# First layer's end rearranged, and head weights squared by pairs in the attention layer

### What is the reference?

```python
# layer 0, its end: 64 hyperedges, PAIRS = 32 steps of two
g = einsum('bne,benf->bnf', coefs1, elu(beta * h + (1 - beta) * agg))
industry = einsum('nm,bmf->bnf', adj / deg, x @ W_ind)
pair = stack([industry, g], axis=2)
coefs2 = softmax(tanh(pair @ fcW + fcb) @ av, axis=-1)   # over the two
x = x + einsum('bnk,bnkf->bnf', coefs2, pair)
# layer 1: 8 heads; per head, with hn = relu(layernorm(x))
h = hn @ Wh                       # h h^T = hn (Wh Wh^T) hn^T
s = where(h @ h.T * adj == 0, -1e16, h @ h.T * adj)
head = softmax(s) @ h + bh
```

### What does the change do?

In layer 0 the degrees are summed in every second step and not in every third, the industry scores are made by half in steps 22 and 25 of the loop (tanh by ScalarE one step later), and half of their negative part of the difference in step 28. The last of the 32 additions goes from GpSimd to VectorE. One mask moves into the loop. The tail after the last fold is cut into two column parts with banks of their own, and the mixing is rewritten as 0.5 (tanh + 1)(g - ind) + ind. The head weights are no longer turned and squared in layer 0: pair 0 is done in the opening of layer 1, between and before its two keep-busy products and with ScalarE's copy out ahead of the square root of the norm, pairs 1 to 3 in the first six tiles of head 0.

```diff
-            for s in range(PAIRS):
+            for s in range(PAIRS - 1):
                 pool.wait_ge(S["ex_done"], s + 1)
                 nc.gpsimd.tensor_tensor(r[s % 4][:], r[s % 4][:], ex[s % 2][:], ALU.add).then_inc(S["t_done"], 1)
...
-                if s == PAIRS:
-
-                    after("zc_done", PAIRS)
+                if s in (INVERT + 5, INVERT + 8):
+
+                    q = (s - INVERT - 5) // 3
                     after("ind")
-                    for rows, c in zip(rows_of, halves):
-                        last = scores(ps_a[:, c], rows, ind)
-                    last.then_inc(S["si"], 1)
-
-                    for weights in others[:1]:
-                        weights.turn(pe, ident, ps_b)
-                if s == PAIRS + LAG:
-                    after("si_out")
-                    for weights in others[:1]:
-                        weights.square(pe, ps_a, other_t)
+                    after("si_out", q) if q else None
+                    scores(ps_c[:, halves[1]], rows_of[q], ind).then_inc(S["si"], 1)
+                if s == INVERT + 11:
+                    after("si_out", 2)
+                    minus(0)
...
+            after("u_done", PAIRS)
+            minus(1)
+            for part, c in enumerate(quarters):
+                after("g", part + 1)
+                for q, rows in enumerate(rows_of):
+                    last = nc.tensor.matmul((ps_a, ps_b)[part][:, HALF * q:HALF * q + 2 * P], fcw[rows], g_t[rows, c],
+                                            start=True, stop=True)
+                last.then_inc(S["sg"], 1)
+            for part, c in enumerate(quarters):
+                after("sg_out", part + 1)
+                each_half(diff[part], av_rep[:, 0:F],
+                          [tg[:, 2 * P * (2 * part + q):2 * P * (2 * part + q + 1)] for q in range(2)],
+                          start=False, stop=True).then_inc(S["diff"], 1)
...
+                if n == PAIRS - 2:
+                    after("ex_done", PAIRS)
+                    tt(r[(PAIRS - 1) % 4][:], r[(PAIRS - 1) % 4][:], ex[(PAIRS - 1) % 2][:], ALU.add)\
+                        .then_inc(S["t_last"], 1)
...
-                if s % 3 == 1 and 1 <= s <= 22:
-                    degree(s // 3)
+                if s % 2 == 1 and s < 2 * NT:
+                    degree(s // 2)
...
+                if s in (INVERT + 6, INVERT + 9):
+                    q = (s - INVERT - 6) // 3
+                    after("si", q + 1)
+                    fn(ti[:, halves[q]], ps_c[:, halves[1]], ACT.Tanh, bias=fcb_col[:, 0:1]).then_inc(S["si_out"], 1)
...
+    def turn(self, pe, ident, pair, to):
         pe.wait_ge(self.heads_in, 32)
+        if pair >= 3:
+            pe.wait_ge(self.g_ready, pair - 1)
+        for c in range(2):
+            last = self.nc.tensor.transpose(to[:, c * P:(c + 1) * P], self.ww[:, 2 * pair + c, :], ident[:])
         last.then_inc(self.turned, 1)
 
+    def untie(self, act, pair, src):
+        act.wait_ge(self.turned, pair + 1)
+        if pair:
+            act.wait_ge(self.squared, pair)
+        self.nc.scalar.activation(self.w_t[:], src[:, 0:2 * P], ACT.Copy).then_inc(self.untied, 1)
+
+    def square(self, pe, pair, to):
+        pe.wait_ge(self.untied, pair + 1)
+        for c in range(2):
+            w = self.w_t[:, c * P:(c + 1) * P]
+            last = self.nc.tensor.matmul(to[:, (2 + c) * P:(3 + c) * P], w, w, start=True, stop=True)
         last.then_inc(self.squared, 1)
 
+    def keep(self, act, pair, src):
+        act.wait_ge(self.squared, pair + 1)
+        self.nc.scalar.activation(self.g[:, 2 * pair:2 * pair + 2, :],
+                                  src[:, 2 * P:4 * P].rearrange("p (h c) -> p h c", c=P), ACT.Copy)\
             .then_inc(self.g_ready, 1)
... layer 1, TensorE: in unit(h), behind the scores and the turn of tile i
+                    if h == 0 and i < 6:
+                        pair = 1 + i // 2
+                        weights.square(pe, pair, banks[pair % 2]) if i % 2 else weights.turn(pe, ident, pair, banks[pair % 2])
... and at the opening
-            pe.wait_ge(weights.g_ready, 1)
-            for q in range(2):
-                nc.tensor.matmul(banks[q], ident[:], ww[:, 0:4, :].rearrange("p h d -> p (h d)"), start=True, stop=True)
+            weights.turn(pe, ident, 0, at.ps_turn[0])
+            nc.tensor.matmul(banks[0], ident[:], ww[:, 0:4, :].rearrange("p h d -> p (h d)"), start=True, stop=True)
+            weights.square(pe, 0, at.ps_turn[0])
+            nc.tensor.matmul(banks[1], ident[:], ww[:, 0:4, :].rearrange("p h d -> p (h d)"), start=True, stop=True)
... layer 1, ScalarE
-            norm.on_scalar(act, hx)
+            weights.untie(act, 0, at.ps_turn[0])
+            norm.on_scalar(act, hx, lambda: weights.keep(act, 0, at.ps_turn[0]))
...
                     at.act_exp(act, h, i)
+                    if h == 0 and i < 6:
+                        pair = 1 + i // 2
+                        weights.keep(act, pair, banks[pair % 2]) if i % 2 else weights.untie(act, pair, banks[pair % 2])
... LayerNorm.on_scalar, ahead of its square root
+        if meanwhile:
+            meanwhile()
```

More of the change, by code:

```diff
@@ L40, in layer0 @@
     LAG = 3
+    INVERT = 17
     ps_a, ps_b, ps_c, ps_d = (ctx.enter_context(nc.psum_tensor(f"l0_ps_{n}", [P, N], F32)) for n in "abcd")
@@ L73, in layer0 @@
     h_n = zc[1][:, 0:NT * (F + 1)].rearrange("p (k f) -> p k f", f=F + 1)
-    scrap = other_t = beta[:]
-    tg, ti = zc
+    scrap, ti, tg = beta[:], share, zc[0]
+    quarters = [slice(part * 2 * P, (part + 1) * 2 * P) for part in range(2)]
+    diff, mixed_in = (ps_c[:, HALF:HALF + 2 * P], ps_d[:, 0:2 * P]), (ps_d[:, HALF:HALF + 2 * P], ps_c[:, 0:2 * P])
     g_t, mix, res, base = (t[:, halves[0]] for t in (r[2], r[0], r[1], u[0]))
@@ L90, in layer0 @@
              "turned untied_act untied_dve ind_raw ind_out degrees floored inverted inv_row ind "
-             "b_in zc_done r_done ex_done t_done c_in u_done folded "
-             "si si_out g d sg sg_out diff wt base dw res res_t added ones_set")
+             "b_in zc_done r_done ex_done t_done t_last c_in u_done folded "
+             "si si_out g d sg sg_out diff wt dw res res_t added ones_set")
     S = {n: nc.alloc_semaphore(f"l0_{n}") for n in names.split()}
@@ L204, in industry, with minus @@
                     last.then_inc(S["ind_raw"], 1)
+            def minus(part):
+                each_half(diff[part], av_neg[:, 0:F], [ti[:, 2 * P * (2 * q + part):2 * P * (2 * q + part + 1)] for q in range(2)],
+                          start=True, stop=False)
             def b_in(s):
@@ L304, in _ @@
                     industry(s - LAG)
-                if s == PAIRS - LAG:
+                if s == INVERT + 2:
                     after("ind_out")
@@ L344, in _ @@
                 for k in (2 * part, 2 * part + 1):
-                    last = nc.tensor.transpose(ps_b[:, part * HALF + (k % 2) * P:part * HALF + (k % 2 + 1) * P],
+                    last = nc.tensor.transpose(mixed_in[part][:, (k % 2) * P:(k % 2 + 1) * P],
                                                res[:, k * P:(k + 1) * P], ident[:])
@@ L471, in _ @@
                     zc_step(s)
-                if s == PAIRS - LAG - 2:
+                if s == INVERT:
                     after("degrees", NT)
@@ L476, in _ @@
                     nc.vector.reciprocal(deg[:, 2, :], deg[:, 1, :]).then_inc(S["inverted"], 1)
-                if s == PAIRS - LAG + 1:
+                if s == INVERT + 3:
                     after("inv_row")
@@ L480, in _ @@
                 n = s - LAG
-                after("t_done", n + 1)
+                if s == PAIRS:
+                    mask_of(5)
+                if n == PAIRS - 2:
+                    after("ex_done", PAIRS)
+                    tt(r[(PAIRS - 1) % 4][:], r[(PAIRS - 1) % 4][:], ex[(PAIRS - 1) % 2][:], ALU.add)\
+                        .then_inc(S["t_last"], 1)
+                after("t_done", n + 1) if n < PAIRS - 1 else after("t_last")
                 if n >= 2:
@@ L488, in _ @@
             after("folded", PAIRS)
[L489 to L496, removed]
-                mask_of(k)
[L498 to L502, removed]
+            for part, c in enumerate(quarters):
+                stt(out=g_t[:, c], in0=ps_c[:, c], scalar=-1.0, in1=hlin[:, c], op0=ALU.add, op1=ALU.add)\
+                    .then_inc(S["g"], 1)
+            for part, c in enumerate(quarters):
+                after("g", part + 1)
+                tt(base[:, c], g_t[:, c], ind[:, c], ALU.subtract).then_inc(S["d"], 1)
+            for k in range(6, NT):
+                mask_of(k)
+            for part, c in enumerate(quarters):
+                after("d", part + 1)
+                after("wt", part + 1)
+                stt(out=res[:, c], in0=mix[:, c], scalar=1.0, in1=base[:, c], op0=ALU.add, op1=ALU.mult)\
+                    .then_inc(S["dw"], 1)
                 after("dw", part + 1)
```

(40 more changed lines are left out.)

### What does the profiler show before the change?

The page is one execution under the profiler, slowest core; times in us unless marked ns, Lnnn a source line. Parts: engine busy times, 40 slices in busy tenths (PEclk is TensorE's granted clock), DMA queues, the critical chain, the costliest instruction groups (busy, mean ns, idle before and its releaser), DMA issues. The chain is left out here.

```text
span 457.6 us, 7841 instructions; the slowest of 8 cores (452.9 to 457.6 us)
## 1 busy us (share of the span) xinstructions
PE 388.1 (85%) x3030; PEld 193.3 (42%) x3030; DVE 314.8 (69%) x571; ACT 303.5 (66%) x465; POOL 160.0 (35%) x134
## 2 busy tenths in 40 slices
PE   7566899898995788999999999999997879587683
PEld 6454334333341244444444444444442444364452
DVE  4477888999937697666666776767523855784683
ACT  5354888999843597676767685858543845964881
POOL 3200688999952164333334342424300001000000
PEclk9867799999997999999999999999999998798798
DMA  5760000000000000000000000000000000000001
GB/s 126 251 130 5 0 2 0 0 0 1 0 3 1 0 1 1 1 1 1 2 1 1 0 2 1 1 1 0 1 2 1 1 1 0 1 1 1 2 1 23
DMA packets 9316, 6.56 MB, mean 14 GB/s; under 512 B 7104, under 2 KB 8256, under 8 KB 9280
## 3 DMA queue, kind: packets, MB, share of 16 engines
q1 hardware_dynamic: 9280, 6.07, 5.2%
HBM read 5.81 MB, written 0.26 MB: 13 GB/s over the span
## 5 line engine op out<-in xcount | busy, mean ns | idle before, releaser
L647 DVE CUSTOM_DVE_ANT_0 l_prob<-l_ps_score,mask 128x1024 f32<-128x1024 f32 x72 | 87.9, 1223 | 52.8 <-PE l_ps_score L853 52.1
L665 POOL TENSOR_SCALAR l_prob<-l_prob,l_rowinv 128x1024 f32<-128x1024 f32 x64 | 71.6, 1119 | 113.7 <-DVE l_rowinv L661 113.6
L654 ACT ACTIVATE l_prob<-l_prob,l_negmax 128x1024 f32<-128x1024 f32 x72 | 82.8, 1150 | 18.5 <-DVE l_negmax L647 18.5
L160 POOL TENSOR_TENSOR l_r<-l_r,l_ex 128x1024 f32<-128x1024 f32 x32 | 75.9, 2388 | 36.0 <-ACT l_ex L537 35.9
L853 PE MATMUL l_ps_score<-y,xt 64*128 64x512 f32 x256 | 71.0, 631 | 1.5 <-DVE y L984 1.0
L687 ACT ACTIVATE l_pt<-l_ps_turn 128x512 f32<-128x512 f32 x72 | 43.0, 598 | 42.0 <-PE l_ps_turn L675 41.5
L675 PEld LDWEIGHTS l_ps_turn<-ident,l_prob 64*128 64x128 f32 x1152 | 46.5, 138 | 53.1 <-issue 45.4
L675 PE MATMUL l_ps_turn<-ident,l_prob 64*128 64x64 f32 x1152 | 48.8, 224 | 9.3 <-DVE l_pt L694 8.7
L702 PE MATMUL l_ps_z<-l_pt,twin 128*64 128x512 f32 x224 | 56.6, 608 | 0.0
L694 DVE COPY l_pt<-l_ps_turn 128x512 f32<-128x512 f32 x72 | 48.5, 674 | 7.8 <-PE l_ps_turn L675 7.8
L531 ACT ACTIVATE l_r<-l_zc,l_nagg 128x1024 f32<-128x1024 f32 x32 | 36.6, 1145 | 15.6 <-DVE l_zc L371 15.6
(11 more groups left out here) (303 smaller groups left out, 556.3 us busy)
## 6 DMA issues: line engine op xcount, KB each, us to landing
pairs<-in_adj_dram SPq DMA_DIRECT2D x4, 1024.0 KB, 15.2
l_ww<-in_L_gnn_Wh_dram SPq DMA_DIRECT2D x2, 256.0 KB, 16.5
x<-in_x_dram SPq DMA_DIRECT2D x1, 256.0 KB, 3.2
l_r<-in_L_gnn_H_dram SPq DMA_DIRECT2D x1, 256.0 KB, 3.6
l_wo<-in_L_gnn_W_out_dram SPq DMA_DIRECT2D x1, 256.0 KB, 15.2
out_dram<-x SPq DMA_DIRECT2D x1, 256.0 KB, 2.6
l_w_in<-in_L_gnn_W_dram SPq DMA_DIRECT2D x2, 32.0 KB, 2.7
l_fcw<-in_L_gnn_fcW_dram SPq DMA_DIRECT2D x2, 32.0 KB, 6.3
```

Of the source, the lines that this page charges most:

```text
L160: nc.gpsimd.tensor_tensor(r[s % 4][:], r[s % 4][:], ex[s % 2][:], ALU.add).then_inc(S["t_done"], 1)
L647: self.nc.vector.tensor_tensor_reduce(out=self.prob[i % 4][:], in0=score, in1=mask, scale=-1.0, scalar=3.0e38, op0=ALU.add, op1=ALU.min, a ...
L654: self.nc.scalar.activation(self.prob[i % 4][:], self.prob[i % 4][:], ACT.Exp, bias=self.negmax[:, c], scale=-1.0, accum_out=self.rowsum[: ...
L665: self.nc.gpsimd.tensor_scalar(self.prob[i % 4][:], self.prob[i % 4][:], self.rowinv[:, i % 4:i % 4 + 1], 1.0, ALU.mult, ALU.mult).then_in ...
```

### What were the times without the change?

| | |
|---|---|
| median of 3 runs | 459.72 us |
| profiled execution, its own time | 459.65 us |
| span of its slowest core (core 2) | 457.6 us |
| spans of the 8 cores | 452.9 to 457.6 us |
| TensorE / VectorE / ScalarE / GpSimd busy | 85% / 69% / 66% / 35% |

### What was expected?

The first layer's short serial end and the attention layer's start were taken to decide: -2.65 -2.0 +0.4 +1.5 +4.0 = +1.25 us, giving 461.0 us, 8 times in 10 between 457.2 and 463.5.

### Faster or slower?

New time over old: 1.0075, so slower.

With the change the kernel takes 462.44 us (median of 20 runs, 460.38 to 466.72), and 459.32 us before it (20 runs). The ratio is 1.0075, with a 95% interval of 1.0047 to 1.0103: slower by 0.75%. The profiled execution took 462.06 us, and its slowest core, core 6, spans 460.2 us.

What follows compares the result with a forecast made beforehand.

Steps and rivals of the forecast that it cites:

- Head 0: Attention layer's head 0: scores wait behind squares and ScalarE's copy after an exponential; tiles 2, 4, 6 late, +4.0 us in all.
- The opening: Attention layer's start: first pair's squares behind a keep-busy product and ScalarE's copy delay the square root and what follows, +1.5 us.
- The tail in two column parts: First layer's end, g's start to last addition's start: scores, tanh, difference and mixing overlap, 7.7 us to about 5.7, -2.0 us.
- The start of g: First layer's end: without squaring, head transposes and industry scores before the last fold, g starts at about 134.4, not 137.05, -2.65 us.
- the loop: First layer's loop: two tanh and two score products added there cost perhaps +0.4 us, ScalarE having only 0.2 us free per step.
- The opposite case: Head 0's waits fall largely into TensorE's idle time and cost only 1.5 us, the opening's 0.5; time 457.5 us.

### Why was the prediction right in its direction and range, and where its terms missed?

**The main cause.** The change is slower because the products that square the head weights (the squares) stand in head 0 of the attention layer, in TensorE's program order, behind a copy that ScalarE makes only after an exponential, and the scores of the next tile stand behind the squares. From the start of head 0's first masking on VectorE to that of its seventh it then takes 14.30 us instead of 9.73. With the weights alone put back into the first layer, the stretch is 9.73 us again and the kernel takes 459.85 us, ratio 1.0016 (0.9982 to 1.0049) to the kernel before, where the change has 1.0075 (1.0047 to 1.0103). With nothing but ScalarE's copy put ahead of its exponential the stretch is 11.55 us and the time 459.18 us, ratio 1.0000 (0.9978 to 1.0022). So 2.75 us of the 4.57 come of the copy's place behind the exponential, and 1.82 stay with the added work. With the copy ahead VectorE's waits that are left, 0.39, 0.44 and 0.71 us, are ended by TensorE's scores, which points at TensorE's share; but no run took TensorE's and ScalarE's parts of that work away separately, so their shares are not measured.

**Head 0, forecast +4.0 us, measured +4.57.** The step held: the scores of a tile stand behind the square, the square behind the copy, and the two banks for scores don't cover it. The forecast delays were 2.0, 3.3 and 4.0 us for the third, fifth and seventh tile. Counted from the first masking they were 2.0, 3.6 and 4.6 us (medians over the cores), and the next 56 maskings behind took 159.59 us for 159.56, so it was not recovered, as forecast.

**The opening, forecast +1.5 us, measured +1.21.** In the opening of the attention layer the first pair's squares stood behind the first keep-busy product (one whose result is not used), and ScalarE copied them at 143.61 us, directly before the square root of the norm at 143.89. The mechanism is as forecast; the squares cost 0.96 us and the copy 0.38. The granted clock of that core was 0.50 between 140 and 143.3 us, the lower of its two levels; in head 0, at 1.00, the same four products took 0.71 us. Over the cores the opening took 9.9 to 10.5 us.

**The tail in two column parts, forecast -2.0 us, measured -2.23.** Behind the last fold the work on g was cut into two column parts, so that the engines overlap. From g's start to the last addition's start the slowest cores show 5.46 us for 7.69.

**The start of g, forecast -2.65 us with +0.4 for the loop, measured about -1.0: the step that failed.** g is what VectorE works out behind the last fold. The forecast gave the last of GpSimd's 32 additions to VectorE, priced it at 1.25 us and took it as hidden beside GpSimd's. It took 2.25 us, and the mask moved into the loop (one of eight that VectorE makes of the adjacency for the attention layer) took 1.78, where two take 1.29 together once GpSimd has stopped adding. Both stand on VectorE ahead of one of its last products u. From the 29th of the 32 products to the last it took 8.04 us before the change, 8.28 with it, and 7.07 with the addition given back to GpSimd and the mask put behind the loop again, on each core to 0.03 us. So these two instructions cost 1.21 us on the way to g; putting them back also made GpSimd's last writes of the layer, which wait for the last mask, end later and lengthened the way to the next layer by 0.45 us. From the last u's start to g's start the stretch shrank from 3.99 to 2.48 us, as no squares stood there any more; with the loop's +0.55 that is -0.96 us. Up to the 29th product the loop was 0.3 us behind, near the forecast 0.4, but its cores scatter by more than that. With the two instructions back, 29th product to g took 7.07 + 2.48 = 9.55 us for 8.04 + 3.99 = 12.03 before, 2.5 us less: nearly the whole forecast 2.65 came of what was taken out of TensorE's way, and the work given to VectorE took 1.2 of it back. The forecast had shared the work between two engines without asking whether they slow each other.

The trace's times say how. On core 6 the addition of GpSimd's that ran as VectorE's began ends at 124.67 + 2.81 = 127.48 us, and VectorE's, started at 126.31, ends at 128.56, 1.08 us later; elsewhere in the same execution an addition of that form took VectorE 1.23 us. The mask, started at 123.47, ends 0.55 us behind the GpSimd addition that ran as it began (122.31 + 2.39 = 124.70), and such a mask took 0.67 to 0.75 us earlier in this execution. And GpSimd's next addition took 2.81 us for 2.39: each holds up the other. The Trainium skill, "SBUF — State Buffer", section "Who interferes with whom", says that a VectorE instruction with two SBUF inputs contends with a GpSimd instruction that reads SBUF. The same page of the Trainium skill, section "Summary: rules for kernel authors", says that in this case the second of the two to issue blocks until the first finishes. The trace agrees for the addition, with 1.08 us left after GpSimd's end; the products u, with one input in PSUM, kept their 1.22 us.

**The sum.** Forecast: -2.65 - 2.0 + 0.4 + 1.5 + 4.0 = +1.25 us. Measured stages: +0.55 - 3.74 + 1.21 + 4.57 + 0.4 = +3.0 us, beside 462.44 - 459.32 = 3.12 us. That the two agree to 0.1 us is in part luck, as the +0.55 and the +0.4 (the layers behind the attention layer) are smaller than the scatter of their stages over the cores. The first layer's end accounts for most of the difference to the forecast: 3.2 us gained and not 4.25. Head 0 adds 0.6, the opening takes 0.3 off, and the 0.4 behind was not forecast. That the time was in the range, and slower, rests on the losses having been found, though slower by over 0.3% had a chance of only 0.44. The likeliest time of 461.0 us was 1.4 us too low and the likeliest loss 1.9, since the median before the change was 459.72 us in the first 3 runs and 459.32 in 20. The opposite case, in which head 0's waits fall into idle time and cost only 1.5 us, did not occur.

### What carries over to other kernels?

Work moved into a pipelined stretch is priced by the queue that it joins and not by its duration: look for what stands ahead of it in each engine's program, and put the short producer (a 0.36 us copy) before the long instruction that waits for something else, as that exchange alone gave back 2.75 us here. With two banks for the scores there was no room here for a round trip from TensorE to ScalarE and back. Before work is given to VectorE beside GpSimd, look whether both instructions read their inputs from SBUF at the same time: an addition priced at 1.25 us took 2.25, and with a mask moved along it made the loop's end 1.21 us later, not earlier.

### What did the runs show of the hardware that was not expected?

The layers behind the attention layer's heads scatter from core to core in one execution, though the maskings ahead of them keep their distance to 0.1 us. In the changed kernel's profile the stage from the 63rd masking of the attention layer to the third layer's first reduction took 52.83 us on six cores and 54.15 on cores 6 and 7. The rows below are stretches of core 5 and core 6 (columns: window in us, its length, busy time of PE, PEld, DVE, ACT and POOL, granted clock, DMA share, GB/s). Core 5 first:

```profile
324.00:345.00 21.00, 20.34 (x166) 8.69 (x162) 7.29 (x14) 9.49 (x17) 3.37 (x3) 1.00 0.00 1
345.00:360.00 15.00, 11.34 (x102) 5.00 (x102) 10.20 (x20) 9.34 (x16) 0.00 (x0) 1.00 0.01 2
```

and core 6:

```profile
324.00:345.00 21.00, 20.46 (x166) 8.72 (x162) 7.29 (x14) 9.39 (x16) 3.36 (x3) 1.00 0.00 1
345.00:360.00 15.00, 11.85 (x85) 4.91 (x84) 8.71 (x16) 7.98 (x14) 0.00 (x0) 0.89 0.00 1
```

Both cores did the same work up to 345 us at a granted clock of 1.00 (2.4 GHz). Between 348.1 and 351.5 us core 6 had 0.51, which is the lower level (1.2 GHz) for almost all of that stretch, and core 5 kept 1.00. The spans of the eight cores in this execution run from 456.5 to 460.2 us, and the time is that of the slowest, so a scatter of this size moves an execution by a microsecond or more. It is likely why the stages and the times agree only to about that much; that was not shown. What makes the clock fall on one core and not on another wasn't tried.
